# An mLSTM layer on one core: per-head columns, no division by the denominator, and another order of the work around the end of a half

## The chip, the cores and the metric

The kernel runs on one core of a Trainium2 chip. The metric is the device time of one launch in microseconds, lower is better. A number written as "L868" is line 868 of the kernel before.

## What is computed

The input `x` is 16 sequences of 512 rows of 256 numbers, in float32. The part of the reference that the change touches is this (sizes: 8 heads of 64 columns, `HID` 512):

```python
xn = _layernorm(x, ln_g, ln_b)
x_t = xn @ W_up_l.T + b_up_l;  r_t = xn @ W_up_r.T + b_up_r
x_c = silu(_causal_conv_feat(x_t, conv_w, conv_b))
x_skip = x_c @ W_skip.T + b_skip
q, k = x_c @ W_q.T + b_q, (x_c @ W_k.T + b_k) / 8;  v = x_t @ W_v.T + b_v
i_pre, f_pre = soft caps of x_c @ W_i.T, x_c @ W_f.T;  o = sigmoid(x_t @ W_o.T + b_o)
def step(carry, inp):                      # scanned over the rows of a sequence
    m_t = maximum(ft + m, it); ie = exp(it - m_t); fe = exp(ft - m_t + m)
    c = fe * c + ie * einsum('bhd,bhe->bhde', vt, kt);  n = fe * n + ie * kt
    den = maximum(sum(n * qt), 1.0)
    return (c, n, m_t), einsum('bhde,bhe->bhd', c, qt) / den
h = o * hs                                 # hs: what the scan returned
hn = _layernorm(h per head of 64, mh_g, mh_b)      # eps 1e-6
out = ((hn + x_skip) * silu(r_t)) @ W_down.T + b_down + x
```

Beside it a second, smaller branch (a channel mix with `F_r`, `F_k`, `F_v` on the normalised rows) is added to the result; its matmuls are called `ffn_k`, `ffn_r` and `ffn_v` below.

## The kernel before

**Tiling.** The scan is done in its chunked form. A chunk is a tile of 128 rows (`T`). Two tiles, c = 0 and c = 1, make a half of 256 rows; two halves, h = 0 and h = 1, make a sequence; there are 16 sequences, so 32 halves and 64 tiles. A loop runs over 15 sequences and the last one stands behind it.

**A tile.** TensorE makes `r`, the gate maxima, `skip`, the decay rows, the transposed keys, `v`, and the scores of 8 heads (L829, 64-row operands, two heads side by side on the two row halves of the array). ScalarE turns maxima into the decay matrix `dec`, GpSimd masks it (`mask`, L1192), VectorE multiplies it with the scores (`weigh_scores`, L1472) and copies the values with their bias into `v_sb` (`v_copy`, L1479). Then `numerators` sums in two PSUM banks (`num_ps`) what the state gives (L860: decayed queries times `state`) and what the tile itself gives (L868: `dec` times `v_sb`). The 65th column of a head is its denominator. `state_update` (L880) makes keys times values for the next tile in PSUM `sc_ps`.

A pair of heads shares 128 rows of `state` and 130 columns (`PW`): each head's block stands on its own rows and columns, zeros in the rest. `v_sb` has zeros beside each head's 65 columns for the same reason. So every one of these matmuls streams 130 columns.

**VectorE after the numerators** (`divide_and_gate`): maximum with 1 into `den` (L1487), the decay of `state` (L1490, 520 columns), the reciprocal (L1493), the product with it (L1495), and the output gate (L1501). Then `update_state` for c = 0 (L1514, four pieces on 64 rows) and eight statistics instructions, one for each head (`head_stats`, L1524).

**GpSimd** works in a fixed order in each half: `mask(0)`, `front_scale`, `gain(0)`, `norm_scale(0)` (nine instructions of 8 columns, L1215 to L1223, most waiting for the one before), `mask(1)`, `norm(0)` (L1229 to L1234), `front_base` (L1162, L1164), `gain(1)` (L1198, waits for `gate_skip(1)` of VectorE), `norm_scale(1)`, `norm(1)`, then `front_kact` (L1172), `front_kact_low` (L1178) and `front_add` (L1184).

**The end of a half** holds the head's output path of both tiles (`gt_transposes`, L890, and `down`, which projects them) and, between these, the front of the next half: `conv`, `ffn_k`, `ffn_r`, `o`, `gates`, `q0`, `q1`, `k0`, `ffn_v`, `k1`, `cols`. `ffn_k` needs `mixed_lo` from VectorE (`mix_low(0)`, L1340); `ffn_v` needs `kact_lo` from GpSimd (L1178).

**What sets the order.** Each engine's order is written out by hand, and each waits on semaphores. The results of TensorE pass through four PSUM banks in turn (`ring`); `HALF_END` and `ring_order` say which use takes which bank, and a use waits until the use four places before it has been emptied. On VectorE the second tile's lines in `body` are:

```python
weigh_scores(b, h, c)
gate_skip(b, h, c)
if c == 1:
    v_copy(kind, b, h, 1)
    if front:
        x_low(kind, b, h + 1, n + 1, h2)
        mix(kind, b, h + 1, n + 1, h2)
divide_and_gate(kind, b, h, c)
if c == 1 and front:
    mix_low(n + 1, 0)
```

## Time and profile before

| what | value |
|---|---|
| median of 3 runs | 1810.36 us (1810.28 to 1810.9) |
| the profiled execution, its own time | 1808.74 us |
| its span, first to last instruction | 1807.0 us |
| mean granted TensorE clock | 0.994 |
| TensorE matmul busy | 1688.0 us, 93% |
| VectorE busy | 1459.4 us, 81% |
| GpSimd busy | 1068.5 us, 59% |
| ScalarE busy | 727.1 us, 40% |

The span is what lies between the first and the last instruction; the execution's own time is 1.74 us more. Busy time is the union of an engine's instructions. Matmuls overlap each other, so a pitch (start to start) says more of their cost than the duration of one. The kernel repeats one half 32 times, so a stall that returns in each half counts 32 times.

### The profile page before, as it was taken

The numbers are of one execution on the slowest core, as the hardware profiler recorded it, in microseconds if no ns is written. First come the engines' busy times: TensorE is split into PE (matmuls) and PEld (weight loads), VectorE is DVE, ScalarE is ACT, GpSimd is POOL, SyncE is SP. The second block draws the span as 40 slices with busy tenths as digits, with TensorE's granted clock in tenths as the row PEclk, the third lists the DMA queues.
The fourth block names the chain that finished last, engine by engine and source line by source line (L and its number), as shares of the span: only waits on it lengthen the run. The fifth ranks groups of instructions, "written<-read, shape, count | busy, mean of one in ns | idle before, by whom it ended". The sixth has DMA issues, their size and how long they took to land.

```text
span 1807.0 us, 37358 instructions
## 1 busy us (share of the span) xinstructions
PE 1688.0 (93%) x12664; PEld 1505.5 (83%) x12664; DVE 1459.4 (81%) x3348; ACT 727.1 (40%) x1761; POOL 1068.5 (59%) x1382
## 2 busy tenths in 40 slices
PE   7899999999999999999999999999999999999996
PEld 4788888888888888888888888888888888888885
DVE  4687888888878888888888878888888888888784
ACT  3444334443434444434444434444434444434441
POOL 7266555666555666555666555666555666555664
PEclk9999999999999999999999999999999999999998
DMA  7000000000000000000000000000000000000000
GB/s 219 7 10 13 9 6 12 12 9 12 9 6 12 12 9 12 9 6 12 12 9 12 9 6 12 12 9 12 9 6 12 12 9 12 10 5 12 12 6 8
DMA packets 26377, 26.72 MB, mean 15 GB/s; under 512 B 4320, under 2 KB 22624, under 8 KB 26352
## 3 DMA queue, kind: packets, MB, share of 16 engines
q1 hardware_dynamic: 23888, 26.39, 4.6%
q10 hardware_dynamic: 2464, 0.01, 0.1%
q8 instruction: 14, 0.23, 0.1%
q14 instruction: 11, 0.09, 0.0%
HBM read 18.00 MB, written 8.39 MB: 15 GB/s over the span
## 4 chain that ended last, share of the span: by engine, by line
PE 31%; DVE 31%; issue 19%; POOL 10%; ACT 4%; POOLq 0%; DVEq 0%; ACTq 0%
PE ring L727 7%; PE ring L728 5%; PE ring L729 5%; DVE sk L1446 3%; PE ring L805 3%; PE ring L807 3%; PE ring L806 3%; DVE mixed_lo L1340 3%; POOL mh_sc L1223 3%; DVE dec L1472 3%; DVE row_F L1377 3%; DVE row_M L1382 3%; DVE mixed L1329 2%; DVE row_m L1379 2%; DVE v_sb L1479 2%
## 5 line engine op out<-in xcount | busy, mean ns | idle before, releaser
L1108 ACT ACTIVATE dec<-sc_ps,cols_aw 128x128 f32<-128x128 f32 x512 | 139.4, 383 | 398.4 <-PE sc_ps L816 398.4
L868 PE MATMUL num_ps<-v_sb,dec 128*128 128x130 f32 x1024 | 128.1, 278 | 51.5 <-DVE v_sb L1479 51.5
L1192 POOL TENSOR_SCALAR_AFFINE_SELECT dec<-dec 128x1024 f32<-128x1024 f32 x64 | 70.2, 1096 | 174.3 <-ACT dec L1108 165.8
L868 PEld LDWEIGHTS num_ps<-v_sb,dec 128*128 128x128 f32 x1024 | 119.2, 191 | 57.5 <-issue 53.6
L727 PE MATMUL ring<-xc_hi,wk_hi 128*128 128x256 f32 x512 | 148.0, 289 | 9.1 <-ACT q_t L1082 9.1
L728 PE MATMUL ring<-xc_lo,wq_hi 128*128 128x256 f32 x512 | 144.8, 283 | 0.0
L729 PE MATMUL ring<-xc_hi,wq_lo 128*128 128x256 f32 x512 | 144.8, 283 | 0.0
L728 PE MATMUL ring<-xc_lo,wk_hi 128*128 128x256 f32 x512 | 144.8, 283 | 0.0
L727 PE MATMUL ring<-xc_hi,wq_hi 128*128 128x256 f32 x512 | 144.8, 283 | 0.0
L729 PE MATMUL ring<-xc_hi,wk_lo 128*128 128x256 f32 x512 | 144.7, 283 | 0.0
L1184 POOL TENSOR_TENSOR base<-base,xa 128x512 f32<-128x512 f32 x32 | 41.0, 1281 | 168.7 <-DVE xa L1411 168.7
L1215 POOL TENSOR_TENSOR mh_sc<-mh_st 128x8 f32<-128x8 f32 x64 | 13.5, 211 | 196.0 <-DVE mh_st L1524 196.0
L1198 POOL TENSOR_TENSOR sr<-sr,mhg_all 128x512 f32<-128x512 f32 x64 | 89.3, 1395 | 48.6 <-DVE sk L1446 43.7
L727 PEld LDWEIGHTS ring<-xc_hi,wk_hi 128*128 128x128 f32 x512 | 98.0, 191 | 16.4 <-ACT q_t L1082 16.4
L1223 POOL TENSOR_TENSOR mh_sc<-mh_sc,minus_half 128x8 f32<-128x8 f32 x64 | 105.7, 1652 | 5.0
L805 PE MATMUL ring<-ws_hi,xc_hi 128*128 128x512 f32 x256 | 105.1, 410 | 0.0
L807 PE MATMUL ring<-ws_hi,xc_lo 128*128 128x512 f32 x256 | 100.8, 394 | 0.0
L806 PE MATMUL ring<-ws_lo,xc_hi 128*128 128x512 f32 x256 | 100.7, 394 | 0.0
L1442 DVE TENSOR_TENSOR sk<-ring,bs_all 128x512 f32<-128x512 f32 x64 | 44.1, 689 | 68.1 <-PE ring L807 68.1
L729 PEld LDWEIGHTS ring<-xc_hi,wq_lo 128*128 128x128 f32 x512 | 98.1, 192 | 0.0
L728 PEld LDWEIGHTS ring<-xc_lo,wk_hi 128*128 128x128 f32 x512 | 98.1, 192 | 0.0
L727 PEld LDWEIGHTS ring<-xc_hi,wq_hi 128*128 128x128 f32 x512 | 98.0, 191 | 0.1
(264 smaller groups left out, 6081.9 us busy)
## 6 DMA issues: line engine op xcount, KB each, us to landing
xin<-in_L_attn_x_dram SPq DMA_DIRECT2D x32, 256.0 KB, 2.8
out_dram<-base SPq DMA_DIRECT2D x64, 128.0 KB, 1.7
stage<-in_L_attn_W_q_dram SPq DMA_DIRECT2D x1, 1024.0 KB, 7.4
stage<-in_L_attn_W_k_dram SPq DMA_DIRECT2D x1, 1024.0 KB, 10.0
stage<-in_L_attn_W_v_dram SPq DMA_DIRECT2D x1, 1024.0 KB, 6.2
stage<-in_L_attn_W_o_dram SPq DMA_DIRECT2D x1, 1024.0 KB, 8.4
stage<-in_L_attn_W_skip_dram SPq DMA_DIRECT2D x1, 1024.0 KB, 10.6
ul<-in_L_attn_W_up_l_dram SPq DMA_DIRECT2D x1, 512.0 KB, 5.0
```

Source lines behind the costliest of these rows:

```text
L727: pe.matmul(dst, w[0], act[0], start=first, stop=False, skip_group_check=True)
L728: pe.matmul(dst, w[0], act[1], start=False, stop=False, skip_group_check=True)
L729: return pe.matmul(dst, w[1], act[0], start=False, stop=last, skip_group_check=True)
L805: pe.matmul(bank, lhs[0], w[0][:, k, :], start=k == 0, stop=False)
L806: pe.matmul(bank, lhs[0], w[1][:, k, :], start=False, stop=False)
L807: mm = pe.matmul(bank, lhs[1], w[0][:, k, :], start=False, stop=k == nk - 1)
L868: mm = pe.matmul(num_ps[:, j // 2, j % 2 * PW:(j % 2 + 1) * PW], dec[:, i, j, :], v_sb[:, at:at + PW], start=False, stop=i == 1, skip_grou ...
L1108: ins = nc.scalar.activation(dec[:, j, i, :], sc_ps[:, j, i * T:(i + 1) * T], ACT.Exp, scale=-1.0, bias=cols_aw[:, c, hd:hd + 1])
L1192: nc.gpsimd.affine_select(out=d, in_=d, compare_op=ALU.is_ge, fill=0.0, base=0, pattern=[[0, H], [1, T]], channel_multiplier=-1).then_inc( ...
L1198: nc.gpsimd.tensor_tensor(sr[c][:], sr[c][:], mhg_all[:], ALU.mult).then_inc(gain_ready, 1)
L1223: link(nc.gpsimd.tensor_tensor(rstd, q, minus_half[:], ALU.pow))
L1340: nc.vector.tensor_tensor(flat(lo), flat(mix), flat(hi).bitcast(F32), ALU.subtract).then_inc(mix_lo_ready, 1)
```

## The change

`state` and `v_sb` now hold 65 columns for each head and no zeros. Each decayed-query matmul is split in two, one for each head on its own 64 rows, and all numerator matmuls stream 65 columns; the heads of a pair go to the two banks. The state update is one matmul for each head with 64 weight columns, which writes its own half of the partitions of one bank. VectorE no longer inverts and multiplies by the denominator: the gate is applied to the numerators straight from PSUM in two instructions, and GpSimd adds the squared denominator times epsilon to the variance instead (three more small instructions, one of them a further step in the chain). The decay and the update of `state` are one instruction of 260 columns each. For the second tile `v_copy` stands right behind `weigh_scores`; `gate_skip(1)` goes behind the gate and both `mix_low`. `gt_transposes(0)` goes behind `ffn_k` and `down(0)` behind `o` on TensorE, with the bank order, ScalarE's order and VectorE's order to match.

```diff
-HALF_END = [("gt", 0), None, None, None, ("down", 0), None, None, None, None, None, None, None, ("gt", 1), None, None,
+HALF_END = [None, None, None, ("gt", 0), None, None, ("down", 0), None, None, None, None, None, ("gt", 1), None, None,
             ("down", 1)]
...
-        v_sb = sb("v_sb", [T, H * PW + HD + 1])
+        v_sb = sb("v_sb", [T, H * HW])
...
-        state = sb("state", [T, PAIRS, PW])
+        state = sb("state", [T, PAIRS, HW])
         carry = sb("carry", [T, PAIRS])
-        den = sb("den", [T, 2, 4])
-        mh_st = sb("mh_st", [T, H, 6])
-        mh_sc = sb("mh_sc", [T, 5, H])
+        den = [sb(f"den{c}", [T, PAIRS, 2]) for c in range(2)]
+        mh_st = [sb(f"mh_st{c}", [T, H, 6]) for c in range(2)]
+        mh_sc = sb("mh_sc", [T, 6, H])
...
-                    pe.matmul(num_ps[:, j // 2, j % 2 * PW:(j % 2 + 1) * PW], q_dec[:, j, :], state[:, j, :],
-                              start=j % 2 == 0, stop=False, skip_group_check=True)
+                    for i in range(2):
+                        p = slice(HD * i, HD * (i + 1))
+                        pe.matmul(num_ps[:, i, j * HW:(j + 1) * HW], q_dec[p, j, :], state[p, j, :],
+                                  start=j == 0, stop=False, skip_group_check=True)
                 emptied(kind, b, ("v", h, c))
                 for i in range(2):
-                    pe.wait_ge(sc_emptied[i], sc_free(b, h, c, 2))
+                    pe.wait_ge(sc_emptied[i], sc_free(b, h, c, 2, i))
                     for j in range(PAIRS):
                         hd = 2 * j + i
-                        at = (HD + 1) + PW * hd - (HD + 1) * i
-                        mm = pe.matmul(num_ps[:, j // 2, j % 2 * PW:(j % 2 + 1) * PW], dec[:, i, j, :],
-                                       v_sb[:, at:at + PW], start=False, stop=i == 1, skip_group_check=True)
+                        mm = pe.matmul(num_ps[:, i, j * HW:(j + 1) * HW], dec[:, i, j, :],
+                                       v_sb[:, hd * HW:(hd + 1) * HW], start=False, stop=True, skip_group_check=True)
                 mm.then_inc(num_filled, 1)
 
             def state_update(kind, b, h, c):
 
                 emptied(kind, b, ("kt", h, c))
-                for j in range(2):
+                for j in range(PAIRS):
                     for i in range(2):
-                        pr = 2 * j + i
-                        at = (HD + 1) + PW * 2 * pr
-                        rhs = v_sb[:, at:at + 2 * PW].rearrange("p (s w) -> p s w", s=2)[:, :, 0:HD + 1]
-                        mm = pe.matmul(sc_ps[:, j, i * PW:(i + 1) * PW], k_w[:, pr * T:(pr + 1) * T], rhs,
-                                       start=i == 0, stop=True, skip_group_check=True)
-                    mm.then_inc(sc_filled[j], 1)
+                        hd = 2 * j + i
+                        mm = pe.matmul(sc_ps[HD * i:HD * (i + 1), 0, j * HW:(j + 1) * HW],
+                                       k_w[:, hd * HD:(hd + 1) * HD], v_sb[:, hd * HW:(hd + 1) * HW],
+                                       start=j == 0, stop=True, skip_group_check=True)
+                mm.then_inc(sc_filled[0], 1)
...
-                gt_transposes(kind, b, h, 0, n)
                 if front:
                     conv(*ahead, (h + 1) % 2)
                     ffn_k(*ahead, n + 1)
-                down(kind, b, h, 0)
+                gt_transposes(kind, b, h, 0, n)
                 if front:
                     ffn_r(*ahead, n + 1)
                     tokens(*ahead, 0, "o", xa_t[(h + 1) % 2], wo, KD)
+                down(kind, b, h, 0)
+                if front:
...
+                    if front:
+                        front_conv(kind, b, h + 1, n + 1)
                     gt_copy(kind, b, h, 0)
                     if front:
-                        front_conv(kind, b, h + 1, n + 1)
...
+                s, d, q, mean, rstd, eps = (mh_sc[:, i, :] for i in range(6))
+                pool.wait_ge(den_ready, t + 1)
+                dens = den[c][:].rearrange("p j i -> p (j i)")
+                link(nc.gpsimd.tensor_tensor(eps, dens, dens, ALU.mult), settled=True)
+                link(nc.gpsimd.tensor_scalar(eps, eps, 4.0 * EPS_ATTN, 0.0, ALU.mult, ALU.add))
                 pool.wait_ge(mh_stats_ready, t + 1)
-                s, d, q, mean, rstd = (mh_sc[:, i, :] for i in range(5))
-                mean_e, m2_e, mean_o, m2_o = (mh_st[:, :, i] for i in (1, 2, 4, 5))
+                mean_e, m2_e, mean_o, m2_o = (mh_st[c][:, :, i] for i in (1, 2, 4, 5))
                 nc.gpsimd.tensor_tensor(s, mean_e, mean_o, ALU.add)
                 nc.gpsimd.tensor_tensor(q, m2_e, m2_o, ALU.add)
                 link(nc.gpsimd.tensor_tensor(d, mean_e, mean_o, ALU.subtract), settled=True)
                 nc.gpsimd.tensor_scalar(mean, s, 0.5, 0.0, ALU.mult, ALU.add)
-                nc.gpsimd.tensor_scalar(q, q, 1.0 / HD, 4.0 * EPS_ATTN, ALU.mult, ALU.add)
-                link(nc.gpsimd.tensor_tensor(d, d, d, ALU.mult), settled=True)
+                nc.gpsimd.tensor_scalar(q, q, 1.0 / HD, 0.0, ALU.mult, ALU.add)
+                link(nc.gpsimd.tensor_tensor(d, d, d, ALU.mult))
+                link(nc.gpsimd.tensor_tensor(q, q, eps, ALU.add), settled=True)
...
-            def divide_and_gate(kind, b, h, c):
+            def gate_heads(b, h, c):
 
                 t = tile_of(b, h, c)
                 dve.wait_ge(num_filled, t + 1)
-                num = num_ps[:, :, 0:4 * (HD + 1)].rearrange("p j (i w) -> p j i w", i=4)
-                nc.vector.tensor_scalar(den[:], num[:, :, :, HD], 1.0, None, ALU.max).then_inc(den_ready, 1)
+                num = num_ps[:, :, 0:PAIRS * HW].rearrange("p i (j w) -> p i j w", j=PAIRS)
+                nc.vector.tensor_scalar(den[c][:].rearrange("p j i -> p i j"), num[:, :, :, HD], 1.0, None,
+                                        ALU.max).then_inc(den_ready, 1)
                 if not (h == 1 and c == 1):
 
-                    nc.vector.tensor_tensor(state[:], state[:], carry[:].unsqueeze(2).to_broadcast([T, PAIRS, PW]),
+                    nc.vector.tensor_tensor(state[:], state[:], carry[:].unsqueeze(2).to_broadcast([T, PAIRS, HW]),
                                             ALU.mult).then_inc(state_decayed, 1)
-                dve.wait_ge(den_ready, 2 * t + 1)
-                nc.vector.reciprocal(den[:], den[:]).then_inc(den_ready, 1)
-                dve.wait_ge(den_ready, 2 * t + 2)
-                nc.vector.tensor_tensor(hid[c][:].rearrange("p (j i) d -> p j i d", j=2), num[:, :, :, 0:HD],
-                                        den[:].unsqueeze(3).to_broadcast([T, 2, 4, HD]),
-                                        ALU.mult).then_inc(num_emptied, 1)
-                dve.wait_ge(num_emptied, t + 2)
                 dve.wait_ge(o_tanh_ready, t + 1)
-                flat = hid[c][:].rearrange("p h d -> p (h d)")
-                nc.vector.scalar_tensor_tensor(out=flat, in0=th_o[c][:], scalar=1.0, in1=flat, op0=ALU.add,
-                                               op1=ALU.mult).then_inc(gated[c], 1)
+                by_pair = hid[c][:].rearrange("p (j i) d -> p i j d", i=2)
+                gate = th_o[c][:].rearrange("p (j i d) -> p i j d", i=2, d=HD)
+                for i in range(2):
+                    ins = nc.vector.scalar_tensor_tensor(out=by_pair[:, i], in0=gate[:, i], scalar=1.0,
+                                                         in1=num[:, i, :, 0:HD], op0=ALU.add, op1=ALU.mult)
+                ins.then_inc(num_emptied, 1)
 
             def update_state(b, h, c):
 
                 dve.wait_ge(state_decayed, b * 3 + (2 * h + c + 1))
-                for j in range(2):
-                    dve.wait_ge(sc_filled[j], sc_use(b, h, c, 3))
-                    chunk = sc_ps[:, j, 0:2 * PW].rearrange("p (i w) -> p i w", i=2)
-                    for s in range(2):
-                        p = slice(s * HD, (s + 1) * HD)
-                        w = slice(s * (HD + 1), (s + 1) * (HD + 1))
-                        own = state[p, 2 * j:2 * j + 2, w]
-                        ins = nc.vector.tensor_tensor(own, own, chunk[p, :, w], ALU.add)
-                    ins.then_inc(sc_emptied[j], 1)
+                dve.wait_ge(sc_filled[0], sc_use(b, h, c, 3, 0))
+                chunk = sc_ps[:, 0, 0:PAIRS * HW].rearrange("p (j w) -> p j w", j=PAIRS)
+                nc.vector.tensor_tensor(state[:], state[:], chunk, ALU.add).then_inc(sc_emptied[0], 1)
 
             def head_stats(b, h, c):
 
-                dve.wait_ge(gated[c], b * 2 + (h + 1))
-                if c == 1:
-
-                    dve.wait_ge(out_ready[0], b * 2 + (h + 1))
+                dve.wait_ge(num_emptied, tile_of(b, h, c) + 2)
                 for i in range(H):
-                    ins = nc.vector.bn_stats(mh_st[:, i, :], hid[c][:, i, :])
+                    ins = nc.vector.bn_stats(mh_st[c][:, i, :], hid[c][:, i, :])
                 ins.then_inc(mh_stats_ready, 1)
...
-                        gate_skip(b, h, c)
-                        if c == 1:
+                        if c == 0:
+                            gate_skip(b, h, 0)
+                        else:
                             v_copy(kind, b, h, 1)
                             if front:
                                 x_low(kind, b, h + 1, n + 1, h2)
                                 mix(kind, b, h + 1, n + 1, h2)
-                        divide_and_gate(kind, b, h, c)
-                        if c == 1 and front:
-                            mix_low(n + 1, 0)
+                        gate_heads(b, h, c)
+                        if c == 1:
+                            if front:
+                                mix_low(n + 1, 0)
+                                mix_low(n + 1, 1)
+                            gate_skip(b, h, 1)
                         if c == 0:
                             update_state(b, h, 0)
                         head_stats(b, h, c)
+                    if front:
+                        conv_silu(n + 1)
                     gt_low(kind, b, h, 0)
                     if front:
-                        mix_low(n + 1, 1)
-                        conv_silu(n + 1)
                         conv_low(n + 1)
+                        add_bias(kind, b, h + 1, 0, "o")
                     result(kind, b, h, 0)
-                    if front:
-                        add_bias(kind, b, h + 1, 0, "o")
```

The other lines of the diff rename the counts of the `sc_ps` semaphores, take away the zeroing of `v_sb`, and set the ones of `state` in one instruction.

## Rows read from the trace of the kernel before

**Rows 1.** The page: busy us of each engine, share of the span, instructions.

```profile
PE 1688.0 (93%) x12664; PEld 1505.5 (83%) x12664; DVE 1459.4 (81%) x3348; ACT 727.1 (40%) x1761; POOL 1068.5 (59%) x1382
```

**Rows 2.** Who waited for whom: us in total, times, longest us.

```profile
PE num_ps L868 <- DVE v_sb L1479: 51.5, 32, 2.1
...
PE ring L727 <- DVE mixed_lo L1340: 28.9, 31, 1.1
...
PE ring L727 <- ACT q_t L1082: 9.1, 31, 0.3
```

**Rows 3.** Timeline, TensorE, second tile of a half: start us, us, [idle before].

```profile
1024.43 1.05 PE L860 MATMUL num_ps<-state,q_dec 128*128 128x130 f32 x8
1027.09 2.05 PE L868 MATMUL num_ps<-v_sb,dec 128*128 128x130 f32 x16 [1.60 <-DVE v_sb L1479]
1028.97 0.65 PE L890 MATMUL ring<-ident,hid 128*128 128x128 f32 x4
1029.55 0.36 PE L727 MATMUL ring<-xa_t_hi,wc_hi 128*128 128x256 f32 x1
...
1033.74 0.39 PE L727 MATMUL ring<-mixed_hi,fk_hi 128*128 128x256 f32 x1 [1.11 <-DVE mixed_lo L1340]
```

**Rows 4.** Timeline, the half before that one: TensorE, then GpSimd.

```profile
979.81 0.39 PE L727 MATMUL ring<-mixed_hi,fk_hi 128*128 128x256 f32 x1 [0.76 <-DVE mixed_lo L1340]
...
995.38 0.28 PE L727 MATMUL ring<-fv_hi,kact_hi 128*128 128x256 f32 x1
...
980.86 0.21 POOL L1215 TENSOR_TENSOR mh_sc<-mh_st 128x8 f32<-128x8 f32 x1 [1.65 <-DVE mh_st L1524]
...
984.70 1.65 POOL L1223 TENSOR_TENSOR mh_sc<-mh_sc,minus_half 128x8 f32<-128x8 f32 x1
...
993.58 1.40 POOL L1178 TENSOR_TENSOR kact_lo<-kact,kact_hi 128x512 fp32r<-128x512 f32 x1 [0.74 <-ACT kact_hi L1036]
```

**Rows 5.** Timeline, TensorE, first tile of the half of rows 3.

```profile
1009.38 1.16 PE L829 MATMUL sc_ps<-q_t,k_t 64*128 64x128 f32 x16
1010.47 1.16 PE L860 MATMUL num_ps<-state,q_dec 128*128 128x130 f32 x8
1011.47 1.95 PE L868 MATMUL num_ps<-v_sb,dec 128*128 128x130 f32 x16
1013.25 1.06 PE L880 MATMUL sc_ps<-v_sb,k_w 128*128 128x130 f32 x8
```

**Rows 6.** Timeline, VectorE, the same half.

```profile
1013.54 0.82 DVE L1490 TENSOR_TENSOR state<-state,carry 128x520 f32<-128x520 f32 x1
...
1015.84 1.20 DVE L1514 TENSOR_TENSOR state<-state,sc_ps 64x130 f32<-64x130 f32 x4
1017.08 1.11 DVE L1524 BATCH_NORM_STATS2 mh_st<-hid 128x6 f32<-128x64 f32 x8
...
1025.00 1.36 DVE L1446 TENSOR_TENSOR sk<-sk,sr 128x512 f32<-128x512 f32 x1
1026.28 0.68 DVE L1479 TENSOR_TENSOR v_sb<-ring,bv_all 128x512 f32<-128x512 f32 x1
...
1031.92 1.76 DVE L1340 TENSOR_TENSOR mixed_lo<-mixed,mixed_hi 128x512 fp32r<-128x512 f32 x1
```

**Rows 7.** VectorE by line: busy us, mean ns, idle before.

```profile
L1531 DVE TENSOR_TENSOR base<-ring,base 128x256 f32<-128x256 f32 x64 | 27.0, 422 | 45.2 <-PE ring L729 45.2
```

**Rows 8.** Timeline, GpSimd, the same half.

```profile
1018.26 0.21 POOL L1215 TENSOR_TENSOR mh_sc<-mh_st 128x8 f32<-128x8 f32 x1 [4.46 <-DVE mh_st L1524]
...
1020.64 1.66 POOL L1223 TENSOR_TENSOR mh_sc<-mh_sc,minus_half 128x8 f32<-128x8 f32 x1
1022.57 1.10 POOL L1192 TENSOR_SCALAR_AFFINE_SELECT dec<-dec 128x1024 f32<-128x1024 f32 x1 [0.27 <-POOL mh_sc L1223]
...
1031.61 1.52 POOL L1198 TENSOR_TENSOR sr<-sr,mhg_all 128x512 f32<-128x512 f32 x1 [0.16 <-POOL base L1164]
...
1034.79 0.21 POOL L1215 TENSOR_TENSOR mh_sc<-mh_st 128x8 f32<-128x8 f32 x1 [1.65 <-DVE mh_st L1524]
```

37 lines of the change are left out of this document (16 added, 21 removed).

## The prediction, made before the changed kernel was run

> **What bounds the kernel now.** I read the page first [rows 1]: TensorE's matmuls are in flight 93% of the span, VectorE is busy 81%, GpSimd 59%. TensorE is the engine to follow, but the other 7% matters. The table of waits says where it stands still [rows 2]: 51.5 us for the second tile's `v_sb`, 28.9 us for `mixed_lo`, 9.1 us for a bank that ScalarE empties late (`q_t`). Each comes 31 or 32 times, once in a half. Together they are 89.5 us, about 2.8 us in a half; that is all the change can take from TensorE without taking work from it.
>
> The timeline shows the mechanism. A half lasts from one first `ffn_k` matmul to the next, 979.81 to 1033.74, or 53.9 us [rows 3, 4]. In the second tile TensorE ends L860 at about 1025.5 and starts L868 only at 1027.09, when VectorE has written `v_sb` (1026.28 plus 0.68) [rows 3, 6]. VectorE was late for two reasons. It waited for the mask, which GpSimd started at 1022.57, released by its own L1223, which ended at 1022.30, and not by ScalarE's part [rows 8]. Then, from 1025.00, it did `gate_skip(1)` (1.36 us) ahead of the copy [rows 6]. The second stall, before `ffn_k` at 1033.74, is VectorE's again: `mixed_lo` took 1.76 us from 1031.92 and ended 0.55 us after GpSimd's L1198 ended (1031.61 plus 1.52 is 1033.13) [rows 6, 8]. I read this as VectorE held back while GpSimd works, when both operands are in SBUF.
>
> **What is barely hidden.** `ffn_v` starts at 995.38, and the `kact_lo` it reads ended at 994.98 [rows 4]. From GpSimd's first statistics instruction (980.86) to that end lie 14.12 us without a long idle stretch: `norm_scale(1)`, `norm(1)`, `kact`, `kact_lo`. A TensorE that comes more than 0.4 us earlier meets this chain. It is the key to the size of the gain.
>
> **Removed from VectorE, first tile.** Now: decay of `state` 1013.54, reciprocal, product and gate up to 1015.84, `update_state` 1.20 us, statistics from 1017.08 to 1018.19 [rows 6]. After: the decay has 260 columns instead of 520; a 256-column instruction takes 0.42 [rows 7]. The present decay ends at 1014.36, held by GpSimd as above, and I give the shorter one until 1014.1. Two gates of 256 columns, 0.42 each with a little overlap, end at 1014.9, one update at 1015.25, the statistics, at the 1.11 us they take now, at 1016.3. That is **1.9 us earlier**.
>
> **GpSimd's chain.** The squared denominator is multiplied and scaled while GpSimd waits for the statistics anyway. If the statistics were never late, those two would cost two steps. The third added step is in the chain: 0.3 us, for the eight instructions from L1215 to the start of L1223 take 2.38 (1018.26 to 1020.64) [rows 8]. So L1223 ends 1.6 us earlier, and `mask(1)` runs 1020.9 to 1022.0 instead of 1022.57 to 1023.67.
>
> **TensorE's own cost.** A 32-bit matmul outside transposes and the split weights appears as two passes (8 matmuls of L868 a tile are x16) [rows 5]. From the start of L868 to that of L880 16 passes take 1.78, a pitch of 0.111 us [rows 5]; four transposes of 128 columns take 0.58 to the start of `conv` [rows 3]; and `ffn_k` to `ffn_v` takes 15.57 for 116 matmuls of 256 columns and six of 512, 0.12 for each 256 columns [rows 4]. Twice the columns in a pass of L868's kind would be expected to take twice as long if columns alone set the pitch; 256 against 130 take 0.12 against 0.111, though in another number format. So the load of 128 weight columns is the likelier floor. The bounds for a 65-column pass are 0.056 (half the columns, half the time) and 0.111. I take 0.108, a hair under the rows with 32-bit weights: 0.05 us a tile. The split L860 pairs up like L829: 16 passes of 64 rows in 1.16 us, as long as eight full ones [rows 5]. So no gain and no loss there, and at worst, if the pairs don't form, 0.9 a tile. For the state update the trace has no matmul with 64 weight columns: between 16 passes at 0.056 side by side in pairs (0.45 us) and 16 at 0.111 (1.78), against eight, 0.89, now. I take 0.9.
>
> Changing from 64-row to full operands is seen once: L860 starts 1.09 after L829, whose eight pairs need 0.9, and L868 follows 1.00 after it where eight passes need 0.9 [rows 5]. I count 0.2 to 0.3 a change. Now there are four changes of operand shape in a half; after, eight to ten, of which one falls into a wait for `dec`. Price: 0.25 us in the first tile, 0.4 in the second, 0.4 more in the halves with h = 0, which also update the state there.
>
> The Trainium skill, "TensorEngine Tiling (Array Packing)", Key Properties, speaks against the change: changing the tiling mode drains TensorE, where changing only the tile does not. By that rule each new change costs a drain; the trace agrees, at the 0.2 to 0.3 us just read, and the sum holds it. For the loads the skill's "TensorE: Matmul & The Clock Gate", LDWEIGHTS, gives the number of weight columns over 1.2 GHz whatever the rows, an estimate of 0.053 us for 64; by it the state update would be 0.43 to 0.85 us.
>
> **Second tile, in the clock of this half.** TensorE is 0.25 late when `v` ends, so L860 starts at 1024.9 (change included) and ends 1025.8; L868 starts at **1026.0 instead of 1027.09**. VectorE is ready: the product with the mask runs 1023.3 to 1024.5, `v_copy` waits for TensorE's `v` (about 1024.8) and ends 1025.5. Both reasons for the old stall are gone; what is left is TensorE's own.
>
> From L868 to `conv` there now lie 2.46 us (1027.09 to 1029.55), 0.58 of them `gt_transposes(0)` [rows 3]. Without it `conv` starts at 1027.75 and would be done 2.87 later (24 matmuls), so `ffn_k` can start at 1030.6. The bank of `conv1` is now the one that `mix` empties; `mix` ends at 1028.05, `conv1` starts at 1029.2, so that wait is hidden by `conv0`. `mixed_lo`: after `v_copy` come `x_low` (as long as `v_copy`, 0.65), `mix` (four of 256 columns and two tiny ones, 1.9), the maximum, two gates: 1028.9. GpSimd, earlier by 1.6, holds the SBUF with L1164 (which ends 0.16 before L1198 starts, 1031.45) [rows 8] until 1029.8, so `mix_low(0)` ends at 1030.35. The 28.9 us stall goes too. `ffn_k` starts **3.1 us earlier**, of which 0.55 is given back at once, since the transposes now stand behind it: 2.55.
>
> **Then `ffn_v` meets GpSimd.** `mix_low(1)` ends at 1030.95, `gate_skip(1)` at 1031.6. Only then may GpSimd start L1198, at the same time as now (1031.61), but without a VectorE instruction beside it: 1032.9. The two denominator steps (0.6) follow, and now they are not hidden, since the statistics end at 1032.7. L1215 starts at 1033.5 instead of 1034.79. The rest of the chain is 14.12 now. It gets the extra 0.3. It may lose the slowing by VectorE: in the first tile L1215 to the end of L1223 takes 4.04 (1018.26 to 1022.30), in the second 5.5 (980.86 to 986.35) [rows 4, 8]; I put that down to `mix_low(1)`, `conv_silu` and `conv_low`, which run beside it. `mix_low(1)` and most of `conv_silu` now fall before it. The bounds are 0 and 1.4; I take 0.8. So `kact_lo` ends at 1033.5 + 13.6 = 1047.1, and `ffn_v` starts at 1047.2. TensorE itself could be there at 1030.6 + 0.55 + 15.57 = 1046.7. Now it is 1033.74 + 15.57 = 1049.3. **Gain 2.1 us.** With h = 0, TensorE's extra state update brings both paths to within 0.1 of that point: the same 2.1, within 0.2. Behind `ffn_v` the wait for `q_t` (9.1 over 31, 0.3) shrinks, since ScalarE's chain keeps its distance and `k1` comes later against it: 0.1 more.
>
> **Edits that I cost at nothing.** ScalarE's swap puts `front_conv` ahead of `gt_copy(0)`, as TensorE now makes them; `down(0)` needs the copy only 2.8 us after the transposes (`ffn_r` and `o` cover it), and without that cover it would wait some 1.3 us for copy and `gt_low`. `down(0)` right ahead of `gates` puts `result(0)` between VectorE's `o` bias and the gate chain; `gates` itself (0.9) and ScalarE's two copies behind it cover these 0.4 us, else the gate chain and then `cols` would be 0.4 late. SyncE's store of tile 0 waits for `result(0)` and comes 3 us later; `front_base` of the next half, which waits for it, is 40 us away. The zeroing of `v_sb` falls in the first front, off TensorE's path.
>
> **The sum.** 2.2 us by 31.5 halves (the last has no front) is 69 us. From the profiled execution's 1808.74 us that leaves 1740; the median of the runs shown is 1.6 above that execution, so **1741 us**.
>
> **Rivals.** *GpSimd's chain sets more of it.* No slowing falls away: `kact_lo` ends at 1047.9, gain 1.3 + 0.1, 45 us, 1765. For it: GpSimd's norm instructions then run beside VectorE's gate chain, which is also read from SBUF. Against: the first tile's 4.04. Chance 0.25.
>
> *TensorE cheaper than counted, GpSimd not in the way.* 65-column passes at 0.056 save 0.9 a tile, paired column halves 0.4, and the full 1.4 of slowing goes: gain 2.8, 88 us, 1722. For it: nothing in the trace shows 65 columns. Against: the nearly equal pitch of 130 and 256 columns. Chance 0.15.
>
> *The time moves nowhere.* `gate_skip(1)`, now late, delays L1198 and with it `norm_scale(1)` until `kact_lo` ends where it does now; the wait moves from `v_sb` to `kact_lo`. That needs `gate_skip(1)` 1.3 us later than I place it, 1032.9. Time 1805 to 1814. Chance 0.03.
>
> *Slower: the changes of operand shape.* Five more of them a half. If one costs 0.65 instead of 0.2, the 2.2 is eaten; from there on the kernel is slower. At 0.8 it loses 0.8 us a half: 1835. For it: no trace shows a change to 64 weight columns. Against: L829 to L860. Chance 0.05.
>
> **How the numbers follow.** My own case has 0.50, with 1730 to 1755; the rivals 0.25, 0.15, 0.03 and 0.05; 0.02 is left for what I have not thought of. Leaving out the last three and the outer edge of the cheap case, the range is 1718 to 1780. Within 0.2% (3.6 us) is what a measurement of this kernel can't tell from no change. Faster by more than that: 0.50 + 0.25 + 0.15 + 0.02 = 0.92. Slower: 0.05. Same: 0.03.
>
> **What would show it.** Right: the wait L868 for `v_sb` is gone or under 10 us, `mixed_lo` under 10; `mask(1)` starts 1.5 us nearer to the maxima; a new wait of `ffn_v` for `kact_lo`, 0.3 to 1 us in a half; L868's passes at 0.105 to 0.112; 0.2 us gaps before and after the state update. Wrong: L868's pitch near 0.06; L860 or the new L880 not in pairs; the new wait over 1.5 us; `gate_skip(1)` or the decay held up by GpSimd longer than one instruction.

## The result, and the profile of the changed kernel

The changed kernel takes **1764.61 us** (median of four runs, 1763.75 to 1765.26) against 1810.32 us; the ratio is 0.9749, with a 95% interval from 0.9737 to 0.9760. It is 46 us faster. That lies in the range that was given (1718 to 1780), 24 us above the time held likeliest (1741) and outside the 1730 to 1755 that the prediction gave its own case.

The page after, beside [rows 1], with the chain that ended last:

```profile
PE 1686.4 (96%) x13560; PEld 1492.8 (85%) x13560; DVE 1384.1 (78%) x3123; ACT 722.0 (41%) x1761; POOL 1092.0 (62%) x1574
...
POOL 37%; PE 34%; issue 18%; DVE 5%; POOLq 2%; ACT 0%; DVEq 0%; ACTq 0%
```

TensorE went from 93% to 96%, and over a third of the chain that ended last lies on GpSimd. Who waited, on TensorE, beside [rows 2]:

```profile
PE ring L726 <- POOL kact_lo L1179: 43.2, 31, 3.0
...
PE num_ps L868 <- DVE v_sb L1484: 0.7, 1, 0.7
```

Both old stalls are gone, `mixed_lo`'s too, and a new one of 1.4 us in each half stands before `ffn_v`. The half that answers to [rows 3], with h = 1, on TensorE (the numerators' line is still L868; L861 is the old L860, and L726 to L728 are the split matmuls):

```profile
1000.67 1.11 PE L861 MATMUL num_ps<-state,q_dec 64*128 64x65 f32 x16
1001.71 2.00 PE L868 MATMUL num_ps<-v_sb,dec 128*128 128x65 f32 x16
1003.52 0.36 PE L726 MATMUL ring<-xa_t_hi,wc_hi 128*128 128x256 f32 x1
...
1006.43 0.28 PE L726 MATMUL ring<-mixed_hi,fk_hi 128*128 128x256 f32 x1
...
1023.80 0.39 PE L726 MATMUL ring<-fv_hi,kact_hi 128*128 128x256 f32 x1 [1.32 <-POOL kact_lo L1179]
```

`conv` and `ffn_k` follow L868 with no pause. GpSimd in the same half, beside [rows 8]:

```profile
1007.52 1.29 POOL L1199 TENSOR_TENSOR sr<-sr,mhg_all 128x512 f32<-128x512 f32 x1 [1.83 <-DVE sk L1451]
1008.76 0.66 POOL L1216 TENSOR_TENSOR mh_sc<-den 128x8 f32<-128x8 f32 x1
1009.62 0.41 POOL L1217 TENSOR_SCALAR mh_sc<-mh_sc 128x8 f32<-128x8 f32 x1 [0.20 <-POOL mh_sc L1216]
1010.11 0.21 POOL L1220 TENSOR_TENSOR mh_sc<-mh_st 128x8 f32<-128x8 f32 x1
...
1018.63 1.56 POOL L1240 TENSOR_TENSOR hid<-hid,sk 128x512 f32<-128x512 f32 x1
1020.14 1.42 POOL L1173 TENSOR_TENSOR kact<-kact 128x512 f32<-128x512 f32 x1
1022.31 1.44 POOL L1179 TENSOR_TENSOR kact_lo<-kact,kact_hi 128x512 fp32r<-128x512 f32 x1 [0.74 <-ACT kact_hi L1036]
```

And VectorE, from `gate_skip(1)` to the last step that the exponentials need (the chain of eight-partition rows is the gates'):

```profile
1006.76 0.68 DVE L1451 TENSOR_TENSOR sk<-sk,sr 128x512 f32<-128x512 f32 x1
1007.37 1.10 DVE L1517 BATCH_NORM_STATS2 mh_st<-hid 128x6 f32<-128x64 f32 x8
...
1014.95 0.41 DVE L1376 TENSOR_TENSOR row_i<-ring,row_i 8x256 f32<-8x256 f32 x1 [1.56 <-ACT row_f L1057]
...
1019.13 1.60 DVE L1385 TENSOR_TENSOR_SCAN row_m<-row_f,row_m,row_i 8x256 f32<-8x256 f32 x1
1020.76 1.08 DVE L1387 TENSOR_TENSOR rows_aw<-row_i,row_F 8x256 f32<-8x256 f32 x1
1021.77 0.41 DVE L1388 TENSOR_TENSOR row_M<-row_m,row_F 8x256 f32<-8x256 f32 x1
...
1022.56 1.47 DVE L1399 TENSOR_TENSOR row_i<-row_m,row_M 8x256 f32<-8x256 f32 x1
```

Read these two side by side. L1385 ends at 1020.73, 0.54 after GpSimd's L1240 (1020.19); L1399 ends at 1024.03, 0.28 after L1179 (1023.75). L1387 and L1399 have 256 columns on eight partitions, as L1388 has, which takes 0.41: it runs while GpSimd stands idle between L1173 (ends 1021.56) and L1179. All four read both operands from SBUF. L1376 reads one from PSUM (`ring`) and takes 0.41 too, though GpSimd's L1235 (1014.88 to 1015.92) runs beside it. So the two engines take turns where VectorE reads SBUF twice.

**Where the 46 us came from.** I took each half apart at L868 of the second tile; these are medians over twelve halves of each kind, in us.

| stretch | before, h = 1 | after, h = 1 | before, h = 0 | after, h = 0 |
|---|---|---|---|---|
| L868 of tile 1 to `ffn_v` | 22.22 | 22.10 | 22.57 | 23.15 |
| `ffn_v` to the next half's first `r` | 7.14 | 6.72 | 7.13 | 6.69 |
| `r` to L868 of tile 0 | 8.96 | 8.77 | 8.94 | 8.80 |
| L868 of tile 0 to that of tile 1 | 15.62 | 14.44 | 15.62 | 14.44 |
| whole half | 53.94 | 52.03 | 54.26 | 53.08 |

The halves with h = 1 gain 1.91 and those with h = 0 gain 1.18, 1.55 in the mean; 31 halves give 48 us, 2 more than the runs show. Of each half's gain 1.18 is the stall at `v_sb`. The three microseconds by which `ffn_k` was to come earlier against the old kernel are there (L868 itself 1.18, and 4.72 instead of 6.65 behind it), and but for 1.3 they are given back before `ffn_v`, with h = 0 but for 0.6.

### The profile page after: what moved, and what is told of

Same layout as the page of the kernel before. It is cut to its first block, busy times and chain, and to the rows that moved or that the text cites. A ratio compares the mean times of both kernels' runs of the same rounds, so it can differ in the third digit from the quotient of the medians.

```text
span 1763.5 us, 39449 instructions
## 1 busy us (share of the span) xinstructions
PE 1686.4 (96%) x13560; PEld 1492.8 (85%) x13560; DVE 1384.1 (78%) x3123; ACT 722.0 (41%) x1761; POOL 1092.0 (62%) x1574
## 4 chain that ended last, share of the span: by engine, by line
POOL 37%; PE 34%; issue 18%; DVE 5%; POOLq 2%; ACT 0%; DVEq 0%; ACTq 0%
POOL mh_sc L1229 6%; POOL hid L1239 5%; PE ring L726 5%; POOL hid L1235 4%; PE ring L728 4%; PE ring L727 4%; PE ring L804 4%; PE num_ps L868 4%; PE ring L805 4%; PE ring L806 4%; POOL hid L1240 3%; POOL kact_lo L1179 3%; POOL kact L1173 2%; POOL sr L1199 2%; POOL base L1165 2%
## 5 line engine op out<-in xcount | busy, mean ns | idle before, releaser
L1199 POOL TENSOR_TENSOR sr<-sr,mhg_all 128x512 f32<-128x512 f32 x64 | 81.8, 1278 | 118.1 <-DVE sk L1451 118.1
L726 PE MATMUL ring<-xc_hi,wk_hi 128*128 128x256 f32 x512 | 148.0, 289 | 0.0
L728 PE MATMUL ring<-xc_hi,wk_lo 128*128 128x256 f32 x512 | 145.1, 283 | 0.0
L728 PE MATMUL ring<-xc_hi,wq_lo 128*128 128x256 f32 x512 | 144.8, 283 | 0.0
L726 PE MATMUL ring<-xc_hi,wq_hi 128*128 128x256 f32 x512 | 144.8, 283 | 0.0
L868 PE MATMUL num_ps<-v_sb,dec 128*128 128x65 f32 x1024 | 127.9, 278 | 0.9 <-DVE v_sb L1484 0.7
L868 PEld LDWEIGHTS num_ps<-v_sb,dec 128*128 128x128 f32 x1024 | 119.1, 191 | 5.7 <-DVE v_sb L1484 0.9
L726 PEld LDWEIGHTS ring<-xc_hi,wk_hi 128*128 128x128 f32 x512 | 98.4, 192 | 0.0
L728 PEld LDWEIGHTS ring<-xc_hi,wk_lo 128*128 128x128 f32 x512 | 98.3, 192 | 0.0
L728 PEld LDWEIGHTS ring<-xc_hi,wq_lo 128*128 128x128 f32 x512 | 97.6, 191 | 0.0
L726 PEld LDWEIGHTS ring<-xc_hi,wq_hi 128*128 128x128 f32 x512 | 97.5, 190 | 0.0
## 6 DMA issues: line engine op xcount, KB each, us to landing
stage<-in_L_attn_W_k_dram SPq DMA_DIRECT2D x1, 1024.0 KB, 10.3
```

The source lines that it names most:

```text
L726: pe.matmul(dst, w[0], act[0], start=first, stop=False, skip_group_check=True)
L728: return pe.matmul(dst, w[1], act[0], start=False, stop=last, skip_group_check=True)
L868: mm = pe.matmul(num_ps[:, i, j * HW:(j + 1) * HW], dec[:, i, j, :], v_sb[:, hd * HW:(hd + 1) * HW], start=False, stop=True, skip_group_ch ...
L1199: nc.gpsimd.tensor_tensor(sr[c][:], sr[c][:], mhg_all[:], ALU.mult).then_inc(gain_ready, 1)
```

## The experiments

The length of a half (median, from one second tile's L868 to the next, with h = 0 and h = 1 at its start) tells more than the total, so it stands beside it. In e4 and i1 some halves hold a stretch at a lower clock, told of below, and others don't: there both lengths are given. Their four runs lie far apart, too: 1817.4 to 1828.4 us for e4 and 1810.3 to 1827.5 for i1.

| kernel | us | ratio to before, 95% interval | half, h = 0 | half, h = 1 |
|---|---|---|---|---|
| before | 1810.32 | | 54.26 | 53.94 |
| changed | 1764.61 | 0.9749 [0.9737, 0.9760] | 53.08 | 52.03 |
| e1, denominator steps first | 1758.40 | 0.9715 [0.9699, 0.9731] | 52.88 | 51.86 |
| e2, `kact_lo` first | 1763.05 | 0.9742 [0.9726, 0.9758] | 53.04 | 52.01 |
| e3, both | 1759.52 | 0.9720 [0.9704, 0.9736] | 52.85 | 51.98 |
| e4, `gate_skip(1)` put back | 1821.32 | 1.0057 [1.0040, 1.0074] | 54.27 or 55.36 | 52.88 or 54.83 |
| f1, q1's copy first | 1765.12 | 0.9750 [0.9734, 0.9766] | 53.10 | 52.05 |
| f2, e2 and f1 | 1764.07 | 0.9746 [0.9729, 0.9762] | 53.07 | 52.16 |
| f3, e3 and f1 | 1767.08 | 0.9759 [0.9742, 0.9775] | 53.17 | 52.22 |
| g1, before with v first | 1807.93 | 0.9989 [0.9979, 0.9998] | 54.39 | 53.76 |
| h1, e3 with q1 behind `kact_hi` | 1750.70 | 0.9673 [0.9657, 0.9690] | 52.62 | 51.67 |
| i1, changed with the old orders | 1822.25 | 1.0073 [1.0056, 1.0090] | 54.2 to 55.9 | 52.47 (12 of 15) |
| i2, before with the new orders | 1804.60 | 0.9967 [0.9955, 0.9980] | 54.29 | 53.66 |
| h3, h1 with `gt_lo(1)` early | 1726.85 | 0.9542 [0.9529, 0.9555] | 51.53 | 51.35 |

**e1: is it the length of GpSimd's chain?**

`norm_eps` holds the two denominator steps, taken out of `norm_scale`:

```diff
...
+                    k = norm_eps(b, h, 1)
                     gain(b, h, 1)
-                    norm(b, h, 1, *norm_scale(b, h, 1))
+                    norm(b, h, 1, *norm_scale(b, h, 1, k))
...
```

> The changed kernel, but in the second tile GpSimd squares and scales the denominator ahead of gain(1), while it waits for gate_skip(1) anyway. In the changed kernel gain(1) ends 7.1 us after the start of L868 of the second tile (h = 1), the two steps then take until 8.4, and the statistics have been ready since 6.8. Theory A (GpSimd's chain from there sets ffn_v, and the two steps cost 1.25 us in the open, not 0.6): norm_scale(1) starts 1.25 earlier, ffn_v is released 1.25 earlier, TensorE is ready for it at 20.8 (20.85 needed): 31 halves by 1.25 is 39 us, 1726 us (1720 to 1735). Rival B (TensorE or another engine has become the bound; the wait of 43 us at ffn_v is made good elsewhere): 1755 to 1765. Rival C (an earlier chain meets other VectorE instructions and is slowed by them as much as it starts earlier): 1745 to 1760.

Measured: 1758.4, so 6 us instead of 39, and theory A fell. The number lies in the ranges of both rivals. GpSimd after the edit (L1231 and L1232 are the steps that were L1220 and L1221):

```profile
1004.11 1.29 POOL L1199 TENSOR_TENSOR sr<-sr,mhg_all 128x512 f32<-128x512 f32 x1 [0.69 <-DVE sk L1463]
1005.36 0.66 POOL L1231 TENSOR_TENSOR mh_sc<-mh_st 128x8 f32<-128x8 f32 x1
1005.98 0.65 POOL L1232 TENSOR_TENSOR mh_sc<-mh_st 128x8 f32<-128x8 f32 x1
1006.60 0.21 POOL L1233 TENSOR_TENSOR mh_sc<-mh_st 128x8 f32<-128x8 f32 x1
```

The chain starts 1.26 us earlier against L868 (7.14 instead of 8.40), and `kact_lo` ends 0.20 earlier (21.84 instead of 22.04). Two steps of 0.21 now fall beside VectorE's silu products and take 0.66 and 0.65, which is 0.9 of the loss. That is rival C. Rival B is not out by this run: q1's copy on ScalarE, which matters in e2, also ends 0.19 earlier (23.73 instead of 23.92 after L868), and 0.2 us in 31 halves is the 6 us.

**e2, e3: take the rest of the norm out of the way of `kact_lo`.**

```diff
...
-                    norm(b, h, 1, *norm_scale(b, h, 1))
+                    scaled = norm_scale(b, h, 1)
                     if front:
                         front_kact(kind, b, h + 1, n + 1)
-                        front_kact_low(n + 1)
+                        norm(b, h, 1, *scaled, lambda: front_kact_low(n + 1))
...
```

`norm` calls its last argument behind its second instruction. e2 has this edit alone, e3 that of e1 as well.

> The changed kernel, but GpSimd squares kact ahead of the four instructions of norm(1), and computes kact_lo between the second and the third of them; the denominator steps stay where the change has them. That takes norm(1) out of the chain to ffn_v. Theory A (the chain alone holds ffn_v; TensorE could start it 1.3 us earlier, 1.35 with h = 0): 31 halves by 1.3 is 41 us, 1724 us (1718 to 1732); the transposes of the second tile come late enough for an output that is ready at 21.1. Rival B (TensorE's own work is the bound already): 1755 to 1765. Rival D (the output of norm(1), now 2.9 us later, holds up gt(1) behind ffn_v): 1735 to 1755 and a new wait of L889 for hid.

> Both edits of the two kernels beside it: denominator steps ahead of gain(1), kact and kact_lo ahead of the rest of norm(1). Theory A (either edit alone frees TensorE at ffn_v, TensorE then runs on its own work): no more than 10 us under the better of the two, 1715 to 1726. If the gains add up to 2.5 us a half (1685 to 1695), the path ahead of ffn_v was not TensorE's but GpSimd's, through something that I have not seen.

Measured: 1763.05 and 1759.52, both far above theory A; e2 lies in rival B's range. `ffn_v` did start at 20.63 after L868 instead of 22.10, as theory A asked, and the time moved by 1.6 us. None of the stated theories had the reason (TensorE's own work, as rival B had it, is not the bound while it stands and waits); the table of waits of e2 names it:

```profile
PE ring L726 <- ACT q_t L1082: 40.9, 31, 2.0
```

TensorE now stands before `k1`, whose bank q1 still fills. ScalarE copies q1 behind the two exponentials of the gates, and these wait for VectorE's L1399. In the changed kernel that copy ends at 23.92 after L868 and `k1` starts at 23.99. I call such a release by another engine, which TensorE can't start ahead of, a wall: this is a second one, right behind the first and hidden by it.

**e4: put `gate_skip(1)` back ahead of `v_copy`.**

```diff
...
-                        if c == 0:
-                            gate_skip(b, h, 0)
-                        else:
+                        gate_skip(b, h, c)
+                        if c == 1:
                             v_copy(kind, b, h, 1)
...
-                            gate_skip(b, h, 1)
...
```

> The changed kernel, but gate_skip(1) goes back to its old place, between the product with the mask and v_copy of the second tile. Theory A: L868 of the second tile starts 0.7 to 1.4 us later, but gain(1), which waits for gate_skip(1) now, starts right after front_base, 1.4 to 1.8 earlier against L868; the chain to kact_lo ends where it does now, TensorE uses up its spare 1.3 us: same time, 1755 to 1772. Rival E (the order of the two VectorE instructions is where the measured 46 us come from): 1795 to 1810.

Measured: 1821.3, slower than the kernel before and outside both ranges. The first reason is in none of the waits. It is the granted clock of TensorE, here at the start of the front that follows a stall of 1.22 us:

```profile
1035.50 1.11 PE L861 MATMUL num_ps<-state,q_dec 64*128 64x65 f32 x16
1037.83 3.24 PE L868 MATMUL num_ps<-v_sb,dec 128*128 128x65 f32 x16 [1.22 <-DVE v_sb L1484]
1040.83 0.56 PE L726 MATMUL ring<-xa_t_hi,wc_hi 128*128 128x256 f32 x1
```

The stretch and those beside it by windows, and first the same place in another half with h = 1, where the clock stayed (us; busy us and instructions of TensorE, its weight loads, VectorE, ScalarE and GpSimd; then the granted clock, the DMA share and GB/s):

```profile
930.18:936.98 6.80, 6.80 (x60) 6.80 (x60) 6.78 (x20) 4.56 (x10) 5.65 (x7) 1.00 0.15 39
...
1031.00:1037.80 6.80, 5.47 (x54) 4.25 (x51) 6.80 (x10) 2.23 (x6) 6.24 (x6) 1.00 0.00 0
1038.40:1045.20 6.80, 6.80 (x33) 6.80 (x33) 5.04 (x18) 2.10 (x4) 5.16 (x8) 0.50 0.12 39
1045.20:1052.00 6.80, 6.80 (x53) 6.41 (x52) 4.72 (x6) 4.47 (x9) 5.90 (x10) 1.00 0.00 0
```

For 6.8 us TensorE runs at 1.2 GHz, 33 matmuls instead of 60. The stall of 1.2 us stands in all of the 30 halves between 100 and 1700 us, and 22 of them have such a stretch, each from within 1.3 us behind the start of L868; the changed kernel and the kernel before have none there. With h = 1 (nine stretches) a half without one lasts 52.88 us and one with it 54.83; with h = 0 (thirteen) it is 54.27, in only two halves, and 55.36. So a stretch costs 1.95 or 1.09 us, and all of them some 32 us of this trace, which is of the slowest of the four runs (1828.35).

That is half of the loss. Halves at the full clock are still 0.85 (h = 1) and 1.19 (h = 0) longer than in the changed kernel; 31 halves by the mean, 1.02, put this kernel at 1796 us without any stretch, by my estimate. That is in rival E's range, not in theory A's. Theory A had GpSimd right: with h = 1 `kact_lo` ends at 20.81 after an L868 that is 1.30 later, as good as where it ended. What it lacked is again the second wall: q1's copy ends at 23.47, which is 0.85 later, and `k1` waits for it:

```profile
953.11 0.39 PE L726 MATMUL ring<-xc_hi,wk_hi 128*128 128x256 f32 x1 [0.53 <-ACT q_t L1082]
```

**f1, f2, f3: the second wall.** ScalarE copies q1 first:

```diff
                 front_heads(kind, b, r, "q", 0)
+                front_heads(kind, b, r, "q", 1)
                 front_kact_high(n)
                 front_exps(kind, b, r, n)
-                front_heads(kind, b, r, "q", 1)
```

> The changed kernel, but ScalarE copies the bank of q1 ahead of kact_hi and of the two exponentials of the gates, instead of behind them. Theory F (two walls stand side by side behind L868: GpSimd's chain to kact_lo, which releases ffn_v at 22.1 us after the start of L868, and VectorE's gate chain, which releases the exponentials at 22.3 and so q1's copy, whose bank k1 takes, at 23.9): with the second wall gone the first stands, k1 comes when ffn_v and the transposes are done, as now: 1758 to 1766, no gain over 1764.6. Rival G (the second wall alone holds the kernel): 1720 to 1735.

> The changed kernel with kact and kact_lo ahead of the rest of norm(1) on GpSimd, which moved ffn_v forward by 1.5 us and the time by nothing, and q1's copy ahead of the exponentials on ScalarE. Theory F: both walls are off, TensorE keeps its lead of 1.3 to 1.5 us in each half: 31 halves by 1.3 is 40 us: 1718 to 1728. Rival G says the same number here, and differs at the kernel beside it. Rival H (a third wall, the transposes of gt(1) or the maxima, stands within 0.5 us of these): 1740 to 1760.

> As the kernel before it, with the denominator steps ahead of gain(1) as well. Theory F: TensorE is the bound, so 0 to 6 us under it, 1714 to 1726.

Measured: 1765.1, 1764.1 and 1767.1. f1, as its theory F said, shows that the first wall alone is enough to hold the kernel. f2 and f3 met a third one, of rival H's kind; both lie above its range (1740 to 1760) and over 35 us above theory F's. Who waits in f2:

```profile
PE ring L889 <- POOL hid L1241: 41.3, 32, 7.7
```

I had put q1's copy ahead of `kact_hi`; ScalarE then waits for TensorE's q1, `kact_hi` comes at 18.7, GpSimd stands still for it, and the second half of norm(1) ends at 23.6. This third wall is of my own making: in the changed kernel norm(1) ends at 18.5. One thing did get better, VectorE's gate chain in that pause:

```profile
1018.40 0.74 DVE L1388 TENSOR_TENSOR_SCAN row_m<-row_f,row_m,row_i 8x256 f32<-8x256 f32 x1
1019.18 0.41 DVE L1390 TENSOR_TENSOR rows_aw<-row_i,row_F 8x256 f32<-8x256 f32 x1
```

With GpSimd idle (2.91 us, until 1020.73) the scan takes 0.74 instead of 1.60 and the difference 0.41 instead of 1.08. The whole chain up to the exponentials' arguments ends at 19.5 after L868 instead of 22.3.

**h1: all three walls off.** As e3, and on ScalarE, against the changed kernel:

```diff
                 front_heads(kind, b, r, "q", 0)
                 front_kact_high(n)
+                front_heads(kind, b, r, "q", 1)
                 front_exps(kind, b, r, n)
-                front_heads(kind, b, r, "q", 1)
```

> The changed kernel with the denominator steps ahead of gain(1), kact and kact_lo inside norm(1) on GpSimd, and ScalarE in the order q0, kact_hi, q1, exponentials, k0. The run before it had q1 ahead of kact_hi, which held kact_hi until 18.7 and so the second half of norm(1) until 23.6, and gt(1) waited for that. Theory F (three walls, kact_lo at 22.0, the gate chain through q1's copy at 23.9, the output of norm(1) at 23.6, each within 1 us of the others; TensorE needs none of them before 20.7 to 22.5 if all three are moved): kact_lo ends near 18, the output near 21.3, q1's bank is free near 18.8; TensorE keeps 1.2 to 1.4 us in each half, 1716 to 1728. Rival J (what one engine gains there the other loses, since GpSimd and VectorE hold each other up: another wait of 1 us appears): 1750 to 1765.

Measured: 1750.7, at the fast edge of rival J's range (1750 to 1765) and 23 us above theory F's; another wait of 1 us did appear, as J said. TensorE reached `cols` 1.44 us earlier than in the changed kernel (25.59 after L868 instead of 27.03), and then stood still again:

```profile
PE ring L726 <- DVE gt_lo L1369: 36.9, 33, 2.7
```

**h3: the fourth.** As h1, and VectorE makes `gt_lo(1)` (which is what `between` does here) ahead of the parts of g:

```diff
...
                 parts(m_parts, row_M[:], link)
+                ffn_gate(kind, b, r)
+                between()
                 dve.wait_ge(exp_rows_ready, 2 * n + 2)
                 parts(g_parts, row_g[:], link)
...
```

> The kernel with the three walls off (1750.7 us), in which TensorE waits 36.9 us for gt_lo(1) ahead of down(1): with h = 1 it could start at 25.9 us after L868, gt_lo ends at 26.8, because VectorE does it behind the five steps of g_parts, which nobody needs before the next decay. Here the ffn gate and gt_lo(1) go ahead of those five steps. Theory F (a fourth wall, VectorE's, with TensorE's own work behind it): down(1) starts 1.0 us earlier, 31 halves by 1.0: 1717 to 1725. Rival J (again something within 0.3 us takes its place, the maxima or the copy of cols): 1740 to 1751.

Measured: 1726.85, 24 us under h1 and 38 under the changed kernel: theory F, 2 us above its range. The edit to `gt_lo(1)` was not run without the others. The largest wait left on TensorE in the steady halves is

```profile
PE ring L804 <- DVE cols_aw L1439: 7.5, 15, 0.5
```

**g1, i1, i2: which part of the change pays?** g1 is the kernel before with only `v_copy` ahead of `gate_skip(1)`; i2 has all the orders of the change and none of its arithmetic (paired columns, reciprocal and product stay); i1 has the arithmetic and all the old orders.

> The kernel before with one part of the change: in the second tile VectorE copies v ahead of gate_skip(1), which goes behind the first mixed_lo. Nothing else. Theory F: L868 of the second tile starts about 1 us earlier, but gain(1), the statistics and with them GpSimd's chain start 0.7 to 1 us later against it, so kact_lo and ffn_v stay where they are: 1800 to 1812. Rival E (the stall at v_sb is worth its own length): the 51.5 us stall goes down by 1 us a half, 1775 to 1785.

> Own columns per head and no division, as in the changed kernel, but all orders as before (TensorE's and ScalarE's end of a half, VectorE's order in the second tile and behind it). Theory F: these parts alone bring 0 to 0.4 us a half, since they shorten work that does not end last: 1798 to 1812, if TensorE's granted clock stays at 0.99. Theory K: the changed kernel with gate_skip(1) put back showed a clock of 1.2 GHz for 6.8 us from L868 on in three of four halves, which the kernel before did not with a longer stall at the same place; if the narrower matmuls ahead of the stall are what makes the difference, the clock falls here too, 2 to 2.5 us a half: 1835 to 1870. If the clock stays, it was not they.

> The kernel before with the changed kernel's orders on TensorE, ScalarE and VectorE, but with the paired columns, the reciprocal and the product of before. Theory F: the orders carry the whole gain: L868 of the second tile follows that of the first after 14.3 to 14.5 us (v_copy first alone already gave 14.33), and the later ffn_v is held by GpSimd at nearly the same place as in the changed kernel, without the denominator steps and with VectorE's longer division ahead of gate_skip(1): 1755 to 1775. Rival L (the shorter first tile and the cheaper state update are what pays): 1785 to 1805.

g1: 1807.9, as theory F said. L868 of tile 1 follows that of tile 0 after 14.33 us instead of 15.62, even a little less than in the changed kernel, with the mask as late as before; and `ffn_v` follows L868 0.8 to 1.1 us later. Who waits on TensorE now:

```profile
PE ring L727 <- DVE gt_lo L1348: 23.4, 33, 2.7
PE ring L890 <- POOL hid L1234: 18.1, 17, 5.5
PE ring L727 <- ACT q_t L1082: 15.4, 31, 0.5
PE ring L727 <- POOL kact_lo L1178: 13.9, 30, 0.5
```

What is taken from the stalls at `v_sb` (10.3 left of 51.5) and `mixed_lo` (7.8 of 28.9) comes back for the most part at these four (before they had 4.7, 5.8, 9.1 and nothing), two of them GpSimd's and two not.

i2: 1804.6, 30 us above theory F's range and at the slow edge of rival L's. The waits of i2:

```profile
PE ring L727 <- DVE mixed_lo L1342: 38.2, 31, 1.4
...
PE ring L727 <- POOL kact_lo L1180: 15.6, 31, 0.6
```

Without the shorter VectorE work behind L868 the stall at `mixed_lo` does not go (38.2 against 28.9), and `ffn_v` comes 22.88 after L868.

i1: 1822.3. The clock fell, as theory K said, but the time lies under its range (1835 to 1870) and over theory F's. The mean granted clock of the profiled run, which is the fastest of the four (1810.3), and its first wait:

```profile
core 0: 1808.6 us, clock 0.961
```

```profile
PE num_ps L868 <- DVE v_sb L1482: 40.3, 32, 2.2
```

All 14 of its steady halves with h = 0 have a stretch at 1.2 GHz. Where the clock stays (most halves with h = 1) a half takes 52.47 us against 53.94 before: there the arithmetic alone gains 1.47, and it lies between L868 of tile 1 and that of the next tile 0 (36.72 instead of 38.32), not in the first tile. 1.26 of it is there when `ffn_k` starts (5.39 after L868 instead of 6.65): most of that is the stall at `mixed_lo`, 1.11 before and none now. So with h = 1 and at the full clock the arithmetic is what pays, and the orders add 0.4. With h = 0 no half of i1 kept the clock, so what each part is worth there is not shown. In time neither part pays alone (i1 loses 12 us, i2 gains 6, together they gain 46): the orders take away the stall behind which the clock falls.

## Why the prediction was right, and what it had wrong

- **Stall at `v_sb`, L868 1.1 us earlier:** right, 1.18 (15.62 to 14.44), and only 0.7 us of wait is left. The reason given was half wrong. Of the "two reasons" for VectorE's lateness the order alone counts: g1, with the old late mask, gets all of it; e4, with the early mask, gets none (15.74). The 1.9 us of VectorE's first tile are there and the mask starts 1.65 earlier, but they buy nothing at this point: VectorE's product with the mask starts at 12.28 after L868 of tile 0 instead of 12.32. In the changed kernel VectorE waits 1.28 us for TensorE's `skip`, and then its silu product, now beside the mask, takes 1.57 instead of 0.69:

```profile
996.71 1.10 POOL L1193 TENSOR_SCALAR_AFFINE_SELECT dec<-dec 128x1024 f32<-128x1024 f32 x1 [0.32 <-POOL mh_sc L1229]
996.78 1.57 DVE L1441 SCALAR_TENSOR_TENSOR sr<-k_w,sr 128x512 f32<-128x512 f32 x1
```

- **`mixed_lo`, and `ffn_k` at 4.6 after L868:** right, 4.72, and the wait is gone.
- **TensorE's own cost:** L868's pass with 65 columns costs what one with 130 did (127.9 us against 128.1 over 1024), as taken. Split L861 pairs up. From L868's start in the first tile to the next projection it is 2.55 us against 2.60; from the scores' start to L868's 1.93 against 2.09. I had counted 0.25 us dearer, it is 0.2 cheaper; the rival "slower: the changes of operand shape" is out. The state update, from its start to the next matmul:

```profile
989.19 0.69 PE L878 MATMUL sc_ps<-v_sb,k_w 128*64 128x65 f32 x16
989.81 0.50 PE L804 MATMUL ring<-wo_hi,xa_t_hi 128*128 128x512 f32 x1
```

  That is 0.62, with the change of shape in it, against 0.82 for L880; I had taken 0.9 and the change on top. By the estimate from the Trainium skill, "TensorE: Matmul & The Clock Gate", LDWEIGHTS (0.43 to 0.85), it would be the lower end plus a change of 0.2: the trace agrees with that page better than with my value.
- **GpSimd's chain, 13.6 us long:** right. From the first statistics step to the end of `kact_lo` it is 13.64 (1010.11 to 1023.75) against 14.12. So it is not the rival "GpSimd's chain sets more of it", whose number (1765) the result hits: the slowing that I let go did go. The result was inside the range only by the room given to this rival, and the rival was not what happened; so far the hit is luck.
- **Its start, 7.5 after L868: wrong, 8.40.** This is the first mis-sized term, and the reason why the new wait before `ffn_v` is 1.4 us, where 0.3 to 1 was named as the sign of being right. `gate_skip(1)` and `gain(1)` ended where I had them (5.7 and 7.1 against 5.6 and 6.9), but the two denominator steps, priced at 0.6, take 1.35 to the start of the next: the first runs beside VectorE's product and lasts 0.66, and the gaps between dependent steps are 0.2.
- **"With h = 0 the same 2.1, within 0.2": wrong, 0.6** (1.18 at L868, less 0.58 at `ffn_v`). There VectorE decays the state after L868 as well. I had counted TensorE's extra work in that half and left out VectorE's:

```profile
951.79 1.10 DVE L1496 TENSOR_TENSOR state<-state,carry 128x260 f32<-128x260 f32 x1
```

  It is held by GpSimd's base addition, which ends at 952.60; from there `mixed_lo`, `gate_skip(1)` and the chain are 1.0 late.
- **"The wait for `q_t` shrinks, since ScalarE's chain keeps its distance": the step that would have failed next.** ScalarE's chain hangs on VectorE's gate chain, and that on GpSimd. It starts 1.6 us earlier now (13.26 after L868 instead of 14.84) and ends 0.6 earlier (22.3 instead of 22.9). e2 shows what this means: with `kact_lo` 3.9 us ahead (18.18 instead of 22.04) 1.6 us of 1764.6 are gained. Had the denominator steps cost 0.6, the kernel would hardly have come to 1741: e1 starts the chain 1.26 us earlier, more than that difference, and gains 6 us. In the changed kernel itself the wait for `q_t` is hidden, and the stretch behind `ffn_v` is 0.4 shorter, where I had 0.1.
- **Sums.** The rival in which the time moves nowhere needs `gate_skip(1)` about 2.1 us later, the whole gain, and not 1.3; `conv` at 1027.75 should be 1027.9 by its own terms; and 31 halves have a front, not 31.5. None of it moves the forecast by more than 3 us.

In numbers, for a half: 1.18 and 0.12 with h = 1, 1.18 and -0.58 with h = 0, where 2.1 was forecast for both, plus 0.6 behind `ffn_v`, where 0.1 was. The mean is 1.55 against 2.2, times 31.

Not settled: why the clock falls in i1 and e4 and not in the kernel before, which has a longer stall (1.60) at the same place. i1 differs from it in arithmetic alone, so the cause is among the narrower matmuls and VectorE's and GpSimd's steps that go with them; I hold the narrow matmuls for the likelier, but that is a guess, no run changed them alone. Nor is it known why the clock fell in 22 halves of e4 and stayed in eight with the same stall.
